# Spreading the sources of picked tiles by DMA in place of matmuls, with three chunks in eight picking two tiles

### What does this kernel compute?

```python
features = H[id_Xe[0]]                                  # H = x, one row for the source of each edge
Y = relu(concat([features, Xe], axis=1) @ M_W.T + M_b)  # Xe = edge_attr
Z = segment_sum(Y, id_Xe[1], num_segments=6250)         # by destination
H_next = relu(concat([H, Z], axis=1) @ U_W.T + U_b)
out = layernorm(x + H_next)                             # each row, no scale or shift
```

### What does the change do?

Three things change together.

1. The sources of picked tiles are no longer spread by PE. SP issues a DMA for each chunk from 5 on that reads 128 or 256 source numbers (512 or 1024 bytes) from HBM and writes them to all 128 partitions of `src_spread` (3 buffers). ACT's `match_src` reads this int32 tile in SBUF in place of the fp32 one in PSUM. The fp32 copies `src_ones` go.
2. The order changes. SP issues the first three spreads behind the stores of Y_rows, and each later one (chunk c+3) behind the edge load of chunk c, after a wait until ACT has matched chunk c. ACT does `match_src(c+2)` first in its turn c, before the copy of the edges and not behind it.
3. Two tiles are picked where the chunk's number leaves 0, 3 or 6 when divided by 8, and no longer where it is a multiple of 3.

```diff
     def picked_tiles(c):
         if not X <= c < NC:
             return []
-        return [TILES - 2, TILES - 1] if c % 3 == 0 else [TILES - 1]
+        return [TILES - 2, TILES - 1] if c % 8 in (0, 3, 6) else [TILES - 1]
...
+    src_chunks = src[0:NC * CHUNK].rearrange("(c a n) -> c a n", a=1, n=CHUNK)
...
+        src_spread = [sb(f"src_spread{u}", [P, 2 * P], i32) for u in range(SLOTS)]
...
-        src_ones = [sb(f"src_ones{h}", [P, CHUNK - RUN]) for h in range(2)]
...
+            def spread_src(c):
+
+                q, j = c - X, picked_tiles(c)[0]
+                if q >= SLOTS:
+
+                    sp.wait_ge(s_match, q - SLOTS + 1)
+                sp.dma_start(src_spread[q % SLOTS][:, 0:(TILES - j) * P],
+                             src_chunks[c][:, j * P:CHUNK].to_broadcast([P, (TILES - j) * P])
+                             ).then_inc(s_src_spread[q % SLOTS], 16)
+
...
+            for c in range(X, X + SLOTS):
+                spread_src(c)
             for c in range(SLOTS, NC + 1):
                 load_edges(c)
+                if X + SLOTS <= c + SLOTS < NC:
+                    spread_src(c + SLOTS)
...
-            for h0, (b0, n) in enumerate(halves):
-                nc.scalar.copy(src_ones[h0][0:n, :], src_rows[h0][0:n, RUN:CHUNK]).then_inc(s_src_ones, 1)
-
...
-                act.wait_ge(s_src_spread, q + 1)
+                act.wait_ge(s_src_spread[q % SLOTS], 16 * (q // SLOTS + 1))
                 if q >= 2:
 
                     act.wait_ge(s_match_copied, q - 1)
-                nc.scalar.activation(match[q % 2][:, 0:n], p_bc[:, 0:n], ACT.Identity,
+                nc.scalar.activation(match[q % 2][:, 0:n], src_spread[q % SLOTS][:, 0:n], ACT.Identity,
                                      bias=minus_node[:, 0:1]).then_inc(s_match, 1)
...
             for c in range(NC + 1):
+                if picks_of[c + 2]:
+                    match_src(c + 2)
                 if c < NC:
                     copy_edges_T(c + 1)
                 if c + 1 < X:
                     copy_x_rows_T(c + 1)
-                if picks_of[c + 2]:
-                    match_src(c + 2)
                 rectify(c)
...
-            def spread_src(c):
-
-                q, j = c - X, picked_tiles(c)[0]
-                h0, n = (0, P) if c < P else (1, NB)
-                if q == 0:
-                    pe.wait_ge(s_src_ones, 2)
-                if q >= 1:
-
-                    pe.wait_ge(s_match, q)
-                nc.tensor.matmul(p_bc[:, 0:(TILES - j) * P],
-                                 ident[0:n, c - h0 * P:c - h0 * P + 1].to_broadcast([n, P]),
-                                 src_ones[h0][0:n, j * P - RUN:CHUNK - RUN],
-                                 start=True, stop=True).then_inc(s_src_spread, 1)
-
...
-                    if picks_of[c + 2]:
-                        spread_src(c + 2)
                     for k in picks_of[c + 1]:
                         pick(k)
```

More of the change, by code:

```diff
@@ L220, in gnn_residual_layernorm_kernel @@
         s_dst_float = sem("s_dst_float")
-        s_src_ones = sem("s_src_ones")
         s_index_T = sem("s_index_T")
@@ L253, in gnn_residual_layernorm_kernel @@
         s_window_added = sem("s_window_added")
-        s_src_spread = sem("s_src_spread")
+        s_src_spread = [sem(f"s_src_spread{u}") for u in range(SLOTS)]
         s_match = sem("s_match")
```

### Where does the old version spend its time?

One profiled execution on the slowest core, in us unless ns is written; L12 is line 12 of the kernel. 1 busy time (PEld: TensorE's weight loads), 2 busy tenths in 40 slices (PEclk: granted clock), 3 DMA queues, 4 the chain that ended last, 5 costly groups with the idle time before them and its releaser, 6 DMA issues.

```text
span 1690.7 us, 42848 instructions
## 1 busy us (share of the span) xinstructions
PE 1646.8 (97%) x18500; PEld 1580.2 (93%) x18500; DVE 1342.5 (79%) x1372; ACT 321.7 (19%) x647; POOL 1252.5 (74%) x1334
## 2 busy tenths in 40 slices
PE   6899999999999999999999999999999999999995
PEld 5899999999999999999999999999999999999991
DVE  5787887888788788788788878878878878878873
ACT  4421111111111111111111111111111111111113
POOL 6777777777777777777777777777777777777763
PEclk9999999999999999999999999999999999999997
DMA  7222222222222222222222222222222222222211
GB/s 169 63 61 59 59 59 59 59 59 59 59 59 65 58 54 65 59 59 60 59 59 59 59 59 59 64 54 59 65 59 59 60 59 59 59 58 59 59 40 40
DMA packets 143890, 103.59 MB, mean 61 GB/s; under 512 B 97195, under 2 KB 121724, under 8 KB 143698
## 3 DMA queue, kind: packets, MB, share of 16 engines
q0 software_dynamic: 41920, 42.99, 13.4%
q1 hardware_dynamic: 100660, 56.18, 12.8%
q10 hardware_dynamic: 1118, 1.62, 0.4%
HBM read 97.48 MB, written 3.20 MB: 60 GB/s over the span
## 4 chain that ended last, share of the span: by engine, by line
PE 96%; DVE 1%; ACT 1%; issue 0%; DMA 0%; POOL 0%; DVEq 0%; SPq 0%; POOLq 0%; ACTq 0%
PE p_pick L901 61%; PE p_messages L908 13%; PE p_messages L870 10%; PE p_edges_T L852 7%; PE p_bc L888 3%; PE p_messages L954 1%; DMA u_stage<-in_L_gnn_U_W_dram 0%; ACT block_start L445 0%; DVE XZ L638 0%; POOL Y L389 0%; PE p_messages L809 0%; PE p_edges_T L820 0%; DVE onehot_src L693 0%; PE p_pick L784 0%; ACT Y_parts L456 0%
## 5 line engine op out<-in xcount | busy, mean ns | idle before, releaser
L362 POOL DMA_INDIRECT gathered<-Y_rows,src_all x1267 | 1195.7, 944 | 386.2 <-issue 382.8
L901 PE MATMUL p_pick<-Y_parts,onehot_src 128*128 128x192 bf16 x12397 | 1053.9, 246 | 0.4 <-DVE onehot_src L693 0.4
L901 PEld LDWEIGHTS p_pick<-Y_parts,onehot_src 128*128 128x128 bf16 x12397 | 1028.7, 98 | 11.2 <-issue 0.7
L693 DVE TENSOR_TENSOR onehot_src<-p_dve,block_start 128x6272 bf16<-128x6272 int16 x253 | 860.4, 3422 | 6.8 <-DVE p_dve L683 0.2
L471 ACT COPY edges_T<-p_edges_T 128x512 f32<-128x512 f32 x196 | 114.7, 585 | 1181.6 <-PE p_edges_T L852 1181.6
L908 PE MATMUL p_messages<-onehot,messages 128*64 128x72 f32 x3126 | 238.4, 230 | 4.4 <-ACT messages L491 4.4
L908 PEld LDWEIGHTS p_messages<-onehot,messages 128*64 128x64 f32 x3126 | 209.2, 137 | 28.2 <-ACT messages L491 5.0
L870 PE MATMUL p_messages<-w_edges,edges_T 128*128 128x128 f32 x1564 | 212.2, 279 | 3.5 <-ACT edges_T L471 3.4
L870 PEld LDWEIGHTS p_messages<-w_edges,edges_T 128*128 128x128 f32 x1564 | 190.0, 192 | 4.8 <-DVE XZ L701 2.5
L659 DVE TENSOR_REDUCE gathered<-p_pick 128x64 f32<-128x192 f32 x253 | 88.4, 349 | 98.8 <-PE p_pick L901 98.8
L650 DVE SCALAR_TENSOR_TENSOR onehot<-p_dve,base,dst_all 128x576 f32<-128x576 f32 x195 | 157.5, 808 | 0.0
(11 more groups left out here) (100 smaller groups left out, 197.3 us busy)
## 6 DMA issues: line engine op xcount, KB each, us to landing
edges<-in_edge_attr_dram SPq DMA_DIRECT2D x190, 192.0 KB
gathered<-Y_rows,src_all POOLq DMA_INDIRECT x1267
edges<-in_edge_attr_dram SPq DMA_DIRECT2D x191, 64.0 KB
Y_rows<-Y SPq DMA_DIRECT2D x6, 256.0 KB
out_dram<-Y SPq DMA_DIRECT2D x6, 256.0 KB
edges<-in_edge_attr_dram SPq DMA_DIRECT2D x5, 256.0 KB
xb<-in_x_dram SPq DMA_DIRECT2D x1, 768.0 KB
gathered<-in_x_dram,src_first POOLq DMA_INDIRECT x40
```

The costliest lines, as they stand in the source:

```text
L362: nc.gpsimd.indirect_dma_start(out=gathered[c % G][0:parts, j * D:(j + 1) * D], out_offset=None, in_=table, in_offset=bass.IndirectOffsetO ...
L693: nc.vector.tensor_tensor(onehot_src[k % SLOTS][:, :, :], sources.unsqueeze(1).to_broadcast([P, NW, P]), block_start[:, :, :], ALU.is_equa ...
L901: last = nc.tensor.matmul(p_pick[k % 2][:, 0:3 * D], onehot_src[k % SLOTS][:, b, :], Y_parts[:, b, :], start=(b == 0), stop=(b == NW - 1))
```

### How long did it take before?

| | before |
|---|---|
| median of 3 runs | 1693.86 us (1693.01 to 1695.35) |
| the profiled execution | 1692.73 us |
| its span | 1690.7 us |
| PE, share of the span busy | 97% |
| DVE | 79% |
| POOL | 74% |
| ACT | 19% |
| granted PE clock | 0.99 |
| bytes moved | 103.59 MB |

### What was predicted before the run?

PE and POOL were both taken as bounds; 10.0 us fewer gathers and POOL's lead, less 3.0 us of landing, move the tail's addition from 1649.87 to 1636.3: 1693.86 - 13.6 = 1680.3 us, range 1675.5 to 1687.

### What happened to the run time?

The edit saved 1.0% of the run time.

The changed kernel takes 1676.51 us (median of 4 runs, 1676.18 to 1677.15) against 1693.57 us before (4 runs): a ratio of 0.9900, interval 0.9888 to 0.9912, 17.1 us less. The forecast was 1680.3 us, with a range from 1675.5 to 1687. (One number told ahead of the prediction is wrong: the table has 49 blocks of nodes, not 50. The sums used 49.)

The account below looks back on a forecast made before the run.

Parts of the forecast that it names:

- Two engines with almost one rate: Loop: PE and POOL both full; three chunks cost PE 24.99 us and POOL 24.97 us before the change.
- Spreads leave PE, picks come: PE in the loop: spreads save 55.0 us, 8 more picks cost 32.3 us, in sum 22.7 us less.
- Fewer gathers: POOL in the loop: 8 gathers fewer at 1.2485 us each, 10.0 us less.
- The landing: End of a gather: its rows land 3.0 us after POOL is done with it, possible range 0 to 6.6 us.
- The other estimate: Gather landing by the skill's figures: 1.1 us behind POOL's instruction, giving 1678.4 us instead of 1680.3.
- When the lead is eaten: Loop: PE gains 12.7 us on POOL against 7.4 us of lead, so PE begins to wait in the last third.
- The tail: After the loop: PE has nothing to pick, 2.65 us a chunk, so its arrears vanish; last rows added at 1636.3 us.
- SP's new wait and the edges: SP's queue: edges wait behind the match, an estimated 2 us later; costed at nothing, covered by the third buffer.
- Transfer capacity: DMA: 17 MB more, 4 points of share; a spread moves in 0.25 to 0.5 us; taking turns gives 1680.8 us.
- A: Rival, loop: PE stays the bound and the whole 22.7 us come, 1671.2 us; chance 4%.
- B: Rival, POOL at L362: SP's spread issues stretch the gather under way, 20.9 us come back, 1701.2 us; chance 7%.
- C: Rival, POOL's gathers: a flat 0.08 us a spread, 15.2 us, gives 1695.5 us, no gain; chance 4%.

Follow-up runs that it names:

- fewer_gathers: The changed kernel without the first tile's gather in 23 chunks (stale rows used, PE's work the same): 1667.01 us, ratio 0.9851 to the kernel before.
- pe_eighths: The kernel before with only the new choice of picked tiles, PE still spreading: 1724.55 us, ratio 1.0183 to the kernel before.
- spread_twice: The changed kernel with each spread issued twice, the second into a spare tile: 1675.77 us, ratio 0.9897 to the kernel before.
- spread_four: The changed kernel with each spread issued four times, three of them into spare tiles: 1676.86 us, ratio 0.9905 to the kernel before.
- short_picks: The changed kernel with 40 of the 49 matmuls in each pick: 1675.39 us, ratio 0.9893 to the kernel before.
- dma_thirds: The changed kernel with the old choice of tiles, two picks in every third chunk: 1686.10 us, ratio 0.9958 to the kernel before.

### Why was the prediction right, point by point?

*Two engines with almost one rate.* Right, and the centre of it. Either engine alone decides when the other is relieved: 161 us less of PE's work moved the time by 1 us, 28.7 us less of POOL's by 8.3 to 9.5 us, to PE's bound, and the old choice of tiles put 9.6 us back (10.0 expected).

*Spreads leave PE, picks come.* The sum for PE, 22.7 us in all, is 21.8 us over all but the first chunks, where `fewer_gathers` measured 22.9 us. The new choice of tiles alone, `pe_eighths`, cost 33.6 us at the last store, where 34 were expected.

*Fewer gathers.* 10.0 us forecast, 10.3 us measured at the start of the last one.

*The landing.* This is the term of the sum that was furthest off. I took 3.0 us from a 32 KB load of SP; 1.56 us were measured for the gather before the tail's windows, and the tail's addition came 1.84 us behind POOL's last instruction instead of 3.0. With 1.84 the sum gives 14.8 us, and with the 0.3 us that POOL won at the start 15.1, which is the measured difference at that point. The other estimate, from the Trainium skill (DMA: Bandwidth & Descriptors, section Anatomy of one DMA — SWDGE (gpsimd) path), was 1.1 us behind POOL's instruction, so 0.5 us from the measured 1.56 where mine was 1.4 away. The row of a transfer issued by another engine was the poorer guide.

*When the lead is eaten.* DVE first waits for a gather at chunk 81 (697.65 us). PE first waits for DVE's one-hots at 1123.26 us, 68% of the way from the first gather from Y_rows to the last: I said the last third. That did not follow from my own numbers, though: 7.4 us of lead against 12.7 are 58% of the way, some 970 us. With the measured landing of 1.65 us the lead is 8.8 us, 69% of the way. PE's first wait and the waits of the changed kernel:

```profile
...
1123.26 2.96 PE L897 MATMUL p_pick<-Y_parts,onehot_src 128*128 128x192 bf16 x34 [1.23 <-DVE onehot_src L703]
...
DVE p_messages L687 <- DMA gathered<-Y_rows,src_all: 56.1, 44, 3.9
...
PE p_pick L897 <- DVE onehot_src L703: 2.7, 4, 1.2
```

PE's idle time in the loop is these 2.7 us, where I expected some 4. In the tail I expected about 5 us more than before. The wait in front of chunk 194's windows grew from 0.55 to 4.07 us and the one in front of the tail's stayed at 1.25: 3.5 us more, and 1.4 us of slower windows, which the forecast had not counted.

*The tail* takes up PE's arrears: right. In `spread_twice` it took all of 2.9 us, in `spread_four` 4.8 of 6.9 us.

*SP's new wait and the edges.* SP now waits for the match where it waited for the transposes, and PE never waits for edges. A spread lands within 5.3 us, three chunks ahead of its use. SP's longest wait, and the view of the tile `src_spread` (count, duration in ns, then the landing times):

```profile
...
SPq L327 <- ACT match L495: 1267.8, 187, 9.1
```

```profile
...
L327 SPq DMA_DIRECT2D src_spread<-in_src_dram x190: 327/328/640, 35.5 to 1582.5; - x190
...
DMA to landing us min/median/max: 2.8/3.3/5.3
```

*Transfer capacity.* SP's queue went from 12.8% to 17.4% (4 points expected). The rule that each DMA engine takes turns between the queues of POOL and of SP (the Trainium skill, same page, section SWDGE vs HWDGE vs iDMA) is in line with the doubled spreads, which made a gather land 2.6 us later. What one spread a chunk costs there no run shows, as in the kernel before nobody waits for a gather. I had priced a spread at 0.25 to 0.5 us, from bytes alone; the second one cost far more than that in the loop, and nothing at the last gather, as no spread is under way by then.

*The rivals.* A would need PE to be the bound; `short_picks` excludes it. B and C needed gathers stretched by SP's issues: with four times as many, the mean is still 944 ns. The mean of 1001 ns that B leaned on the earlier trace rows had another origin: two of the 40 gathers took 1.86 us (at 47.70) and 1.57 us (at 53.62), 1.5 us of the 2.3 above 40 x 0.944, each started while DVE ran a subtraction for `Y_parts` (L625, 1.8 us). The changed kernel has 1.85 and 1.56 us at the same places.

*What the forecast had no term for.* 1.1 us of the 16.1 us in the spans are the shorter wait for PE's sequencer at the end, where I took everything behind the tail's addition as unchanged. Without them the profile's gain is 15.0 us against the 13.6 us forecast. So the time came out nearer the low end of the range than its middle, with the landing and this wait both to its favour.

### What carries over to other kernels?

An engine that issues indirect transfers can be full at a busy share of 74%: divide the time from its first to its last instruction by their number, and compare with what the other engine needs for the same chunks. Where two engines are full at one rate, an edit that relieves one is worth only the other's lead, and work must be moved in the same edit so that both get shorter. A tail in which the faster engine has to wait is a reserve that hides losses before it: an unchanged time says nothing about a cost until that reserve is counted. And a place where an engine comes late has to be compared with the same place before the loop, as `spread_four` shows, before the loop is blamed.

### What did the runs show of the hardware that was not expected?

Transfers on SP's queue delay the landing of gathers much more than the prediction priced from their bytes: where DVE waits for a gather, the median landing is 1.65 us behind POOL's instruction with one spread of 64 or 128 KB for each chunk, 4.29 us with two, and 5.7 to 6.7 us with four, while the gathers stand 1.2485, 1.2484 and 1.2491 us apart. Whether it is the 128 reads of the same 512 bytes, or only the number of packets in front, was not tried.

After a wait of 4.07 us PE was at half its clock, 0.50 against 1.00, for the windows of a chunk (2.18 us for 1.21), and so it was after 3.20 us in `dma_thirds`; after 0.91 us in `spread_twice` the same windows took 1.21 us.

An indirect gather that POOL started while DVE subtracted two inputs in SBUF (L625) took 1.86 and 1.57 us in the kernel before, and not 0.94. None of the 1267 gathers beside the comparisons of `compare_src`, one input of which lies in PSUM, took more than 0.96 us. No run here separates the two cases.
